# Counting missed tiles on GpSimd, copying scores two banks at a time, and normalising linear attention early in a decoder block

**Profiler page.** How to read it: one execution, slowest core, us unless ns; L and a number is a source line. 1 busy time by engine, 2 the same in 40 slices (tenths; PEclk the granted TensorE clock), 3 DMA queues, 4 the chain that set the end, 5 groups by cost and what they waited for, 6 DMA issues and landing times.

```text
span 653.2 us, 14891 instructions
## 1 busy us (share of the span) xinstructions
PE 481.2 (74%) x4616; PEld 321.6 (49%) x4616; DVE 513.2 (79%) x3369; ACT 387.4 (59%) x917; POOL 261.6 (40%) x206
## 2 busy tenths in 40 slices
PE   4556577778578787877075758793599995999996
PEld 2224345556356555555053536663546642565655
DVE  4797899999799999899797879919645547569876
ACT  2047789999689999999084849960133332322120
POOL 4104176687367677574073447670101001140000
PEclk9857758887968778788667787896598695999999
DMA  6200000000000000000000000000000000000000
GB/s 176 88 0 1 1 2 3 3 4 3 2 3 3 3 3 2 4 2 3 0 2 2 3 2 3 3 3 1 1 0 1 0 1 1 1 0 2 1 17 18
DMA packets 8301, 5.91 MB, mean 9 GB/s; under 512 B 2372, under 2 KB 7694, under 8 KB 8206
## 3 DMA queue, kind: packets, MB, share of 16 engines
q1 hardware_dynamic: 7806, 4.63, 2.5%
q10 hardware_dynamic: 400, 0.20, 0.1%
HBM read 4.30 MB, written 0.52 MB: 7 GB/s over the span
## 4 chain that ended last, share of the span: by engine, by line
DVE 42%; PE 30%; ACT 14%; issue 9%; POOL 2%; DVEq 2%; ACTq 0%; POOLq 0%
DVE lead L1126 9%; DVE nlead L1149 5%; DVE bottom L1145 5%; ACT whh_sb L855 5%; ACT wih_sb L855 5%; PE bank L753 4%; PE bank L740 3%; DVE top L1179 3%; PE bank L735 2%; DVE wa_sb L1183 2%; DVE lower L1139 2%; PE bank L700 2%; PE bank L659 2%; PE bank L541 2%; PE bank L714 1%
## 5 line engine op out<-in xcount | busy, mean ns | idle before, releaser
L541 PE MATMUL bank<-ident,wup_sb 128*128 128x128 f32 x256 | 64.8, 337 | 41.3 <-issue 27.4
L541 PE MATMUL bank<-ident,wdn_sb 128*128 128x128 f32 x256 | 59.9, 320 | 22.9 <-ACT sqd L874 15.9
L541 PEld LDWEIGHTS bank<-ident,wup_sb 128*128 128x128 f32 x256 | 43.1, 168 | 66.4 <-issue 59.6
L541 PEld LDWEIGHTS bank<-ident,wdn_sb 128*128 128x128 f32 x256 | 40.8, 159 | 44.9 <-issue 36.4
L1126 DVE MAX8 lead<-s_own 128x8 f32<-128x39 f32 (+1 forms) x572 | 60.2, 182 | 2.8 <-ACT s_own L846 2.8
L376 POOL TENSOR_SCALAR nlead<-lead 128x156 f32<-128x156 f32 x32 | 19.3, 603 | 104.1 <-DVE lead L1126 104.1
L542 PE MATMUL bank<-far_ident,xnT 128*128 128x128 bf16 x256 | 59.0, 255 | 0.0
L1126 DVE MAX8 lead<-qk 128x8 f32<-128x39 f32 (+1 forms) x520 | 54.9, 181 | 0.0
L542 PE MATMUL bank<-far_ident,wb_sb 128*128 128x128 bf16 x256 | 54.6, 243 | 0.0
L966 ACT ACTIVATE diff<-bank 128x512 f32<-128x512 f32 x32 | 17.4, 595 | 55.4 <-PE bank L735 55.3
L518 PE MATMUL bank<-kT,qm 32*128 32x512 f32 x256 | 41.4, 719 | 10.5 <-ACT qk L846 3.5
(11 more groups left out here) (336 smaller groups left out, 1429.7 us busy)
## 6 DMA issues: line engine op xcount, KB each, us to landing
wdn_sb<-in_L_ffn_W_down_dram SPq DMA_DIRECT2D x1, 1024.0 KB, 9.4
x_sb<-in_x_dram SPq DMA_DIRECT2D x2, 256.0 KB, 3.9
wb_sb<-in_L_ffn_W_B_dram SPq DMA_DIRECT2D x4, 128.0 KB, 3.4
out_dram<-o_tok SPq DMA_DIRECT2D x2, 256.0 KB, 2.6
wa_sb<-in_L_ffn_W_A_dram SPq DMA_DIRECT2D x1, 256.0 KB, 3.8
wqkv<-in_L_attn_Wqkv_dram ACTq DMA_DIRECT2D x1, 192.0 KB, 3.9
wih_sb<-in_L_xattn_gru_wih_dram SPq DMA_DIRECT2D x1, 192.0 KB, 2.5
whh_sb<-in_L_xattn_gru_whh_dram SPq DMA_DIRECT2D x1, 192.0 KB, 2.7
```

The costliest lines, as they stand in the source:

```text
L541: nc.tensor.matmul(t_bank[k % 2][:, part], E[k % 8][:, part], ident[:, :], is_transpose=True, start=True, stop=False)
```

**Timings so far.**

- time, median of 3 runs: 654.17 us (652.88 to 654.80)
- the profiled execution: its own time, span: 654.97 us, 653.2 us
- mean granted TensorE clock: 0.821
- busy: VectorE, TensorE, ScalarE, GpSimd: 513.2, 481.2, 387.4, 261.6 us
- VectorE from the first leaders of one quad to those of the next (201.14 to 210.91 us): 9.77 us
- ScalarE from the first compare of one quad to that of the next (201.26 to 211.03 us): 9.77 us
- VectorE's `missed` (L1164), mean of one in the quads: 174 ns
- GpSimd's `dropped` (L386), mean of one, four for each quad: 1,563 ns
- a power of 128 x 4 on GpSimd (L351), in the chain of waits: 1.02 us
- threshold of the last quad ready, in the chain of waits: 417.04 us

**Reference program.**

```python
# attention block (pre-norm); topk = int(512 * 0.05) = 25
q, k = layernorm(q), layernorm(k)                      # per head, D = 8, H = 16, N = 512, B = 2
scores = einsum('bhnd,bhmd->bhnm', q, k) / sqrt(D)
aw  = softmax(scores)
kth = top_k(aw, 25)[0][..., -1:]                       # the 25th largest of each row of 512
aws = aw * (aw >= kth);  aws = aws / (aws.sum(-1) + 1e-8)
o_s = einsum('bhnm,bhmd->bhnd', aws, v)
qf, kf = softmax(q, -1), softmax(k, -1)                # over the 8 of a head
kv  = einsum('bhnd,bhne->bhde', kf, v)
z   = einsum('bhnd,bhd->bhn', qf, kf.sum(axis=2))
o_l = einsum('bhnd,bhde->bhne', qf, kv) / (z + 1e-6)   # linear attention
a   = sigmoid(alpha)                                   # per head
x   = x + (a * o_s + (1 - a) * o_l) @ Wproj.T + bproj
x   = x + slot_attention(layernorm(x), ctx)            # 3 iterations, GRU cell; 32 context rows
x   = x + mixture_of_experts(layernorm(x))             # 8 experts, 2 chosen for each token
```

**Change tried.**

`find_missed` moves from VectorE to GpSimd. ScalarE takes the scores out two PSUM banks at a time. The denominators of linear attention are computed for each token and head at quad 1 and folded into the queries, and linear attention is finished at quad 5. After the last quad three of its tiles are compared on VectorE, and the order of the work on VectorE, ScalarE and TensorE is another.

```diff
 # GpSimd, once for each quad (moved from VectorE, where it stood between leaders(m, 1) and leaders(m, 2))
+def find_missed(n):
+    pool.wait_ge(s["balance_s"], 4 * n + 4)
+    if n >= 2:
+        pool.wait_ge(s["flag_ps"], n - 1)
+    nc.gpsimd.tensor_scalar(missed[n % 2][:, :], balance[n % 2][:, :], float(N - 1 - 2 * (TOPK - 1)), None,
+                            ALU.is_lt).then_inc(s["missed_s"], 1)
 for m in range(1, QUADS):
+    find_missed(m - 1)
     negated(m)
     dropped(m - 1)
+    if m == 1:
+        divided_queries()
 # ScalarE: scores out of PSUM, two banks in one instruction
-def score_out(n, t):
-    act.wait_ge(s["scores_ps"], k + 1)
-    nc.scalar.activation(S[k % 12], s_bank[t][:, :], ACT.Copy, scale=float(D) ** -0.5)
+def scores_out(n, u):
+    k = 4 * n + 2 * u
+    act.wait_ge(s["scores_ps"], k + 2)
+    nc.scalar.activation(S_pair[k // 2 % 6], s_pair[u][:, :], ACT.Copy, scale=float(D) ** -0.5)
 # VectorE, before the quads: only the keys are divided by their softmax sum, the queries are left as exp
-v.tensor_tensor(groups(feat[...]), groups(sqd[:, b]), each(grec[:, b]), ALU.mult)
+v.tensor_tensor(k_feat, k_feat, of_half(grec[:, b], 1)..., ALU.mult)
 # TensorE, before the quads: the queries are no longer turned here; key sums come out on all partitions
-    transposes([feat[:, TPB * b + j, 0:C] for j in range(TPB)])
-    nc.tensor.matmul(bank[2 + b][:, C:C + 1], feat[:, TPB * b + j, C:2 * C], ones_col[:, :], ...)
+    nc.tensor.matmul(bank[2 + b][:, C:2 * C], ones_col[:, :].to_broadcast([P, P]), feat[:, TPB * b + j, C:2 * C], ...)
 # the denominators of linear attention, token by token: product on GpSimd, sums and reciprocal on VectorE in quad 1
+    nc.gpsimd.tensor_tensor(prod[b], feat[:, TPB * b:TPB * (b + 1), 0:C], kvb[:, b, C:2 * C]..., ALU.mult)
+    v.tensor_reduce(lden[:, b], prod[b]..., op=ALU.add, axis=AX.X)
+    v.scalar_tensor_tensor(out=lsum[:, b], in0=of_half(gden[:, b], 0), scalar=LIN_EPS, in1=lden[:, b], ...)
+    v.reciprocal(lrec..., lsum...)                                   # 128 x 128, one instruction
+    nc.gpsimd.tensor_tensor(q_feat, q_feat, lrec[:, b]..., ALU.mult) # divided_queries, twice
 # quad 4: the queries are turned (8 transposes, 2 copies); quad 5: linear attention (2 matmuls, 2 scaled copies)
+    nc.tensor.transpose(bank[2 + b][:, j * P:(j + 1) * P], feat[:, TPB * b + j, 0:C], ident[:, :])
+    copy(qfT[:, b * N:(b + 1) * N], bank[2 + b][:, :])
+    nc.tensor.matmul(bank[2 + b][:, :], kv_own[:, b, :], qfT[:, b * N:(b + 1) * N], start=True, stop=True)
+    nc.scalar.activation(lin[:, b, :], bank[2 + b][:, :], ACT.Copy, scale=mix[:, 1:2])
 # TensorE, in the last quad (gone):
-def linear(b):
-    for i, own in enumerate((kv_own, ks_own)):
-        nc.tensor.matmul(s_bank[2 * b + i][:, :], own[:, b, :], qfT[:, b * N:(b + 1) * N], start=True, stop=True)
 # VectorE, after the last quad (gone; 128 x 512 each, for b = 0, 1):
-def linear_part(b):
-    link_o(v.tensor_scalar(lin[b], s_bank[2 * b + 1][:, :], LIN_EPS, None, ALU.add))
-    link_o(v.reciprocal(inv[b], lin[b]))
-    link_o(v.scalar_tensor_tensor(out=lin[b], in0=s_bank[2 * b][:, :], scalar=mix[:, 1:2], in1=inv[b], ...))
-dve.wait_ge(s["pt_ps"], 4 * QUADS)
-for b in range(B):
-    linear_part(b)
-    chosen_part(b)          # two halves h of 256 columns each: reciprocal, scale, add
-layer_norm(0, "pr_ps", ...)
 # VectorE, after the last quad's rounds (new order):
+chosen_part(0)              # now one half h of 256 columns: reciprocal, scale, add
+read_flags(QUADS - 1)
+settle(QUADS - 1)
+last_drops()                # tiles 0 to 2 of the last quad are compared here, tile 3 on GpSimd
+chosen_part(1)
+chosen_part(2)
+norm_stats(0, "pr_ps", x1, xb_b)
+chosen_part(3)
+normalised(0, 0, x1)
+norm_stats(1, "pr_ps", x1, xb_b)
+normalised(0, 1, x1)
 # ScalarE, drain: the compares of the last quad come after two of its exponentials; o_bank comes out in two copies
-copy(o_nd[h], o_bank[:, :])
+copy(o_nd[h][:, 2 * P:4 * P], o_bank[:, 2 * P:4 * P])
+copy(o_nd[h][:, 0:2 * P], o_bank[:, 0:2 * P])
 # TensorE, drain: turns and weighings of the last two quads interleaved, projection of b = 0 before the last weighing
+turn(QUADS - 2, 0), turn(QUADS - 2, 1), weigh(QUADS - 3), turn(QUADS - 2, 2), count_missed(QUADS - 1), turn(QUADS - 2, 3)
+turn(QUADS - 1, 0), turn(QUADS - 1, 1), weigh(QUADS - 2), turn(QUADS - 1, 2), turn(QUADS - 1, 3)
+projected(0), weigh(QUADS - 1), whole_sums(3), projected(1)
```

More of the change, by code:

```diff
@@ L48 @@
           + [f"wb{i}" for i in range(2)] + ["qT0", "kT0"] + [f"wup{i}" for i in range(4)] + ["qT1", "kT1"]
-          + [f"wdn{i}" for i in range(4)] + ["qf0", "qf1"])
+          + [f"wdn{i}" for i in range(4)])
 def upto(name):
@@ L145, in build @@
              + [flat(qk, k, 2) for k in range(4)])
+        S_pair = ([s_own[:, 2 * k:2 * k + 2, :].rearrange("p i c -> p (i c)") for k in range(2)] + [flat(x_sb, 0, 8), flat(xn, 0, 8)]
+                  + [flat(qk, k, 4) for k in range(2)])
         E = [flat(wup_sb, k, 4) for k in range(4)] + [flat(wdn_sb, k, 2) for k in range(4)]
@@ L166, in build @@
         ones_col = sb("ones_col", [P, 1])
-        kvb = sb("kvb", [P, B, C + 1])
-        kv_own, ks_own = sb("kv_own", [P, B, C]), sb("ks_own", [P, B, C])
+        kvb = sb("kvb", [P, B, 2 * C])
+        kv_own = sb("kv_own", [P, B, C])
+        lden, lsum, lrec = (sb(n, [P, B, TPB, H]) for n in ("lden", "lsum", "lrec"))
         o_tok = sb("o_tok", [P, B, TPB, C])
@@ L174, in build @@
         slots = sb("slots", [C, B, N])
+        lin = qfT[:, :].rearrange("p (b n) -> p b n", b=B)
         o_nd = [slots[:, k, :] for k in range(2)] + [o_tok[:, k].rearrange("p j c -> p (j c)") for k in range(2)]
+        prod = [o_tok[:, b] for b in range(B)]
         sqT = sqd[:, :, 0:N]
@@ L208, in build @@
         w12 = sb("w12", [P, B, 2, TPB])
-        eq, ew = (kv_own[:, i, :].rearrange("p (b i j e) -> p b i j e", b=B, i=2, j=TPB) for i in range(2))
+        eq, ew = (kvb[:, i, 0:C].rearrange("p (b i j e) -> p b i j e", b=B, i=2, j=TPB) for i in range(2))
         wfull = sb("wfull", [P, B, TPB, EXPERTS])
@@ L213, in build @@
         acc = o_tok
-        bank = [ctx.enter_context(nc.psum_tensor(f"bank{i}", [P, 512], F32)) for i in range(8)]
+        twin = {i: ctx.enter_context(nc.psum_tensor(f"banks{i}{i + 1}", [P, 1024], F32)) for i in (0, 2, 4, 6)}
+        bank = [twin[i - i % 2][:, (i % 2) * 512:(i % 2 + 1) * 512] for i in range(8)]
+        s_pair = [twin[0], twin[4]]
         s_bank = [bank[i] for i in (0, 1, 4, 5)]
@@ L377, in negated @@
                                         lead[n % 2][:, :, :, 0:HIGH], -1.0, None, ALU.mult).then_inc(s["nlead_s"], 1)
+            def find_missed(n):
[4 more added lines that the diff above has]
+                                        ALU.is_lt).then_inc(s["missed_s"], 1)
             def dropped(n):
                 pool.wait_ge(s["cut_s"], n + 1)
-                for t in range(4):
+                for t in range(4) if n < QUADS - 1 else (3,):
                     k = 4 * n + t
@@ L403, in _, with divided_queries @@
                                         ALU.mult).then_inc(s["kv_own_s"], 1)
-                nc.gpsimd.tensor_scalar(ks_own[:, b, :], blockmask[:, :, :].rearrange("p h e -> p (h e)"), kvb[:, b, C:C + 1],
-                                        None, ALU.mult).then_inc(s["kv_own_s"], 1)
+                nc.gpsimd.tensor_tensor(prod[b], feat[:, TPB * b:TPB * (b + 1), 0:C],
+                                        kvb[:, b, C:2 * C].rearrange("p (o c) -> p o c", o=1).to_broadcast([P, TPB, C]),
+                                        ALU.mult).then_inc(s["prod_s"], 1)
+            def divided_queries():
+                pool.wait_ge(s["lrec_s"], 1)
+                for b in range(B):
+                    q_feat = feat[:, TPB * b:TPB * (b + 1), 0:C].rearrange("p t (h d) -> p t h d", d=D)
+                    nc.gpsimd.tensor_tensor(q_feat, q_feat, lrec[:, b].rearrange("p t (h o) -> p t h o", o=1).to_broadcast([P, TPB, H, D]),
+                                            ALU.mult).then_inc(s["qn_s"], 1)
             for m in range(1, QUADS):
+                find_missed(m - 1)
                 negated(m)
                 dropped(m - 1)
+                if m == 1:
+                    divided_queries()
                 if m % 8 == 0:
                     whole_sums(m // 8 - 1)
+            find_missed(QUADS - 1)
             dropped(QUADS - 1)
@@ L512, in scores @@
                 if n:
-                    pe.wait_ge(s["scores_sb"], 4 * n)
+                    pe.wait_ge(s["scores_sb"], 2 * n)
                 if b == 1 and j == 0:
@@ L535, in turn @@
                 pe.wait_ge(s["exp_s"], k + 1)
-                pe.wait_ge(s["drop_s"], k + 1)
+                if n < QUADS - 1:
+                    pe.wait_ge(s["drop_s"], k + 1)
+                elif t < 3:
+                    pe.wait_ge(s["drop_v"], t + 1)
+                else:
+                    pe.wait_ge(s["drop_s"], k - 2)
```

(166 more changed lines are left out.)

51 lines of the change are left out of this document (8 added, 43 removed).

**Forecast.** VectorE and ScalarE were taken to bind the quads together, and VectorE alone the chain behind the last quad. From 654 us, minus 10 in the quads, minus 24 behind them, plus 2 for early work: 622 us, range 610 to 635.

**After the run.** The kernel now needs 2.9% less time.

The changed kernel takes 632.25 us (631.38 to 635.12, 5 runs) beside 654.14 us (649.62 to 654.80, 5 runs) before, a ratio of 0.9707 (95% interval 0.9664 to 0.9749): 22 us faster. The forecast was 622 us with a range of 610 to 635. The range held the time; the likeliest case was 10 us too low.

What follows compares the result with a forecast made beforehand.

Steps and rivals of the forecast that it cites:

- The limit in the quads: In the quads: VectorE loses its compare wait and the mark, ScalarE becomes the limit; 9.77 to about 9.4 us, 10 us.
- The joined copies: ScalarE's score copies in the quads: joining two bank copies saves an estimated 0.1 us a pair, 0.2 a quad.
- The price of the early work: Small reductions on VectorE in quad 1 and extra turns and copies in quads 4 and 5 cost an estimated 2 us.
- The sum behind the last quad: Behind the last quad, where VectorE alone was taken as the chain: shorter work there saves 24 us.
- the linear parts on VectorE: Behind the last quad: both linear attention parts, 4.9 us each, leave VectorE, saving 9.8 us.
- three chosen halves: Behind the last quad: three of four chosen halves, 2.67 us each, run while TensorE and ScalarE drain, saving 8.0 us.
- the linear matmuls: Behind the last quad: linear attention's matmuls leave the chain, saving 3.6 us.
- quicker drops: Last quad's drops: four of 1.56 us on GpSimd become one beside three short ones on VectorE, saving about 3 us.
- The other side: In every quad: the missed count on GpSimd costs 1.02 us and arrives too late, giving 666 us; chance of slower 0.02.

**Why the prediction was right in its direction and 10 us too low.**

The kernel became faster for two reasons. Behind the last quad VectorE no longer does all of the combination of chosen and linear attention alone: the stage from the last threshold to slot attention, here called the drain, fell from 41.9 to 25.6 us, 16.3 of the 20.4 us between the two profiles. In the quads VectorE no longer waits for the compares to mark missed tiles: with the mark alone put back on VectorE the quads took 356.6 us instead of 348.2, and the kernel 640.0 us, 0.985 of the kernel before where the changed kernel is at 0.971.

- **The limit in the quads.** The forecast said that VectorE's wait for the compares (0.57 us a quad) and the mark (0.17) would go, ScalarE would take over as the limit, and a quad would fall from 9.77 to 9.4 us, 10 us in all. The mechanism was right: undisturbed quads take 9.1 to 9.5, ScalarE idles less than 0.1 us in 13 of 20 of them, and with linear attention left late the quads fell from 353.6 to 342.3 us, 11.3 less. The sizes were partly luck. The wait was 0.37 us in an ordinary quad; 0.57 is the mean with three long waits, one of them behind the quads. And ScalarE was taken to need 9.6 us, where a cycle with single copies and without idle time takes 9.46.
- **The joined copies.** They were to save 0.1 us a pair. Measured from start to start they save 0.04 (0.90 us beside 2 x 0.47), and with single copies put back the quads took only 1.5 to 1.9 us more, 1.6 of it in two quads that stood out. The small term was over-sized; it cancels against the 9.6 us, which were too many.
- **The price of the early work.** This is one step that failed: the forecast had 2 us for the reductions in quad 1 and the turns and copies in quads 4 and 5. With linear attention put back late the quads took 5.9 us less. Quad 1 paid 0.7, quad 2 1.8 and quads 4 to 6 the rest, 3.3. The operations were counted and their place in the queues was not. The mark waited 2.1 us on GpSimd behind the division of the queries; the count waited on TensorE behind turns that waited for ScalarE's copies, so VectorE idled 1.9 us. With the count put ahead of the turns, quads 4 to 6 took 30.2 us instead of 31.4.
- **The sum behind the last quad.** This is the other step that failed, and the larger: 24 us forecast, 16.3 measured. Its parts were 9.8 for the linear parts on VectorE, 8.0 for three chosen halves, 3.6 for the linear matmuls and 3 for quicker drops. The first two together came out: VectorE's stretch of the chain fell from 20.5 to 2.8 us, 17.7 less. The other two, 6.6 us, were to bring that stretch forward, and it begins 1.6 us later instead, 15.2 us after the end of the last threshold where it was 13.6. The last turn did come 2.3 us sooner. But before, the last weighing and its copy (until 445.2 us) lay under VectorE's linear work, which began at 440.3; now VectorE's last half must wait for them, 3.9 us from the last turn on, with 0.95 us for the first batch's projection in it. The forecast gave them no price. The linear matmuls gave less than their length because they had run beside the compares on ScalarE: the flags are read 4.4 us after the start of the last threshold, where it was 5.5. The drops did get shorter, from 7.2 us after the flags to 3.4, but the last two turns also stand behind a weighing on TensorE (430.06 to 431.95 us), and the drops were not tried alone.
- **What the runs say of single terms.** With linear attention late in the otherwise changed kernel the drain took 10.6 us more, where the forecast has 13.4: 3.5 from the matmuls, which delay the compares in the new order, and 7.1 from VectorE, which has 3.2 us of idle time there. With the chosen halves together at the end, and the first batch's projection and statistics behind them, it took 6.3 us more, where the forecast has 8.0 for the halves alone.
- **The other side** (666 us, if a mark on GpSimd cost 1.02 us as the power does and came too late in every quad) did not come: the mark takes 0.22 us there, and VectorE waits for the sum behind it only now and then, 13.4 us in ten waits, three of them in quads 2, 4 and 5 with 5.5. Quads 9 and 17 show the mechanism on a small scale: there the mark stood behind 1.1 us of other work on GpSimd, and they took 0.8 us more than their neighbours; with the mark back on VectorE they took 9.8 us like the rest.

The reciprocal is why the linear parts were dear: 3.35 us for 128 x 512, where the addition ahead of it, of the same size, took 0.69. The early form needs 128 x 128 reciprocals in one instruction, 0.95 us, since the denominator belongs to a token and a head and not to each of its columns. The Trainium skill, "VectorE: DVE Perf Modes", section "First, the fixed hardware budget", says that the reciprocal is an iterated division with a repeat count of 8; the trace, at 4.9 times the addition, agrees that it is more than one pass over the tile.

What stays open: whether the early form of linear attention is worth anything as it was placed. By the stages it gains 4.7 us (10.6 at the end, 5.9 paid in the quads), but with it late the kernel took 633.9 us, where the changed kernel took 632.3 and 633.7. By the ratio to the kernel before, 0.976 beside 0.971 and 0.970, it is 3 to 4 us slower late, with intervals that overlap. The quicker drops were not undone by themselves either. Nor was the order of the turns and weighings on TensorE undone by itself.

**What to carry to other kernels.**

When work leaves the end of a chain, its length isn't yet the gain: look for what else was running under it, as that becomes the new end. Work moved into a busy pipeline costs more than its own time when its result stands in an in-order queue ahead of something that the limiting engine waits for; put the short message that another engine waits for ahead of the long work. Where two engines are nearly full, taking a wait from one is worth only what the other has left.

**What the runs showed of the hardware.**

A tiny operation of 128 x 4 on GpSimd takes 0.22 us where it is a compare with a constant and 1.02 us where it is a power, so one is no measure of the other.

A ScalarE copy of 128 x 1024 across two PSUM banks is nearly as dear as two of 128 x 512: joining saves 0.04 us here. In the rows the next instruction starts 0.10 us ahead of the end of the one before, after both forms.

The same projection, four matmuls recorded as eight passes, takes 1.11 us or 2.07 us in one profile. TensorE's rows after:

```profile
433.37 1.11 PE L660 MATMUL banks<-wprojT,qm 128*128 128x128 f32 x8
440.25 2.07 PE L660 MATMUL banks<-wprojT,qm 128*128 128x128 f32 x8 [3.24 <-DVE qm L1332]
```

The windows of both, and of the stretch between (the column after the busy times is the granted clock):

```profile
433.40:434.40 1.00, 1.00 (x10) 0.89 (x8) 0.95 (x2) 0.68 (x2) 0.00 (x0) 1.00 0.00 0
440.30:442.30 2.00, 2.00 (x9) 2.00 (x10) 0.92 (x4) 0.00 (x0) 0.00 (x0) 0.50 0.04 8
437.00:440.20 3.20, 0.01 (x1) 0.00 (x0) 2.67 (x4) 0.66 (x2) 1.04 (x1) 1.00 0.00 0
```

The second runs at a granted clock of 0.50 (1.2 GHz), after TensorE had waited 3.24 us for VectorE, a stretch in which the granted clock still stood at 1.00; the first at 1.00 (2.4 GHz), straight behind other work. In the kernel before both projections took 2.08 us at 0.50, after waits of 6.10 and 8.11 us. So the wait costs 1 us more than itself. That an idle array falls to the lower level is what the Trainium skill says too, "TensorE: Matmul & The Clock Gate", section "What's actually happening"; the trace agrees.

The stages that an edit doesn't touch move too. Slot attention with the experts took 183.5 to 185.4 us at a granted clock of 0.92 to 0.90 (181.8 at 0.93 with linear attention late). To the first threshold the kernels with the changed kernel's own code there took 71.5 to 73.9 us, and this doesn't follow the granted clock (73.9 us at 0.82, 71.5 at 0.83, 72.3 at 0.86); its cause stays open. A difference of 2 to 4 us between two of these kernels is only to be trusted in the stage where the edit lies.
